# Graph passes of a four-layer graph network: norm operands in PSUM, the residual on another engine, and a new order of the attention's turning

## What was changed

In both graph passes the norm's scale and shift and the two triangular masks are copied into PSUM once and read from there; the two PSUM banks that they take held the turned weights, which now go through three tiles in SBUF. In the second graph pass the inner norm is done by two fused VectorE operations instead of one ScalarE and two VectorE operations, the ReLU goes from VectorE to ScalarE, and the residual add from VectorE to GpSimd. The normalised and masked attention is written by one fused operation for each unit instead of by two for a group, and PE transposes it after the first unit's projections of its own group instead of at the end of the group before. A weight's transposing, rounding and low part are placed in three successive units. At the start of the kernel the first rows and the first matrix are loaded ahead of all else from two queues, and the clearing of the value tiles goes from VectorE to GpSimd.

The diff, cut to its core:

```diff
...
+            def first(queue, parts):
+                for j in parts:
+                    queue.dma_start(self.xa[0][32 * j:32 * j + 32, :, :], spread(first_rows)[0, j]).then_inc(self.s_xa[0], 16)
+                self.load_matrix(queue, 0, first_mat, True, parts)
             @block.sync
             def _(sp):
-                self.load(sp, first_mats, first_turned)
+                first(sp, (0, 1))
+            @block.scalar
+            def _(act):
+                first(act, (2, 3))
...
-                for b in range(2):
-                    nc.vector.memset(self.v2[b][:, :, :, :], 0.0).then_inc(c_zero, 1)
...
-                rows_in(0, 0)
+                shared.load_matrix(sp, 1, me.mats[1], True)
                 rows_in(1, 1)
+                shared.load_matrix(sp, 3, me.mats[3], False)
...
+                if me.k == 0 and g == 0:
+                    nc.gpsimd.memset(v2[g][:, :, :, :], 0.0).then_inc(shared.c_v2, 1)
...
-                for step in range(KT):
-                    weight_high(me, step, w_bank(step))
...
+                if me.k == 0 and pos == 6:
+                    act.wait_ge(shared.c_v2, 2)
...
-        gain = a.sb("gain", [P, D])
-        shift = a.sb("shift", [P, D])
+        wt = [a.sb(f"wt{b}", [P, D]) for b in range(3)]
...
-        attn = a.sb("attn", [P, UNITS, NODES])
...
-        ps_w = [a.ps(f"ps_w{b}", [P, 512]) for b in range(2)]
+        ps_gain = a.ps("ps_gain", [P, 512])
+        ps_shift = a.ps("ps_shift", [P, 512])
+        held = ps_gain[:, D:].rearrange("p (j c) -> p j c", j=2)
...
-        def next_step(i, s):
-            j = (i - groups + 2) * UNITS + s if isinstance(i, int) else -1
-            return () if j < 0 else (7, 8) if j == 7 else (j,)
+        UNIT_OF_STEP = (3, 4, 5, *range(units - 8, units - 2))
+        def steps_at(i, s, later):
+            if not isinstance(i, int):
+                return ()
+            return tuple(j for j, n in enumerate(UNIT_OF_STEP) if n + later == i * UNITS + s)
...
             def rstd(n, b, eps, at, ready, ve, rs):
                 if inside(n, units):
                     pool.wait_ge(ready, n + 1)
-                    if ends:
-                        nc.gpsimd.tensor_tensor(ln[b][:, at + 4:at + 5], ln[b][:, at:at + 1], minus[:, :], ALU.mult).then_inc(ve, 1)
                     nc.gpsimd.tensor_tensor(ln[b][:, at + 2:at + 3], ln[b][:, at + 1:at + 2], eps[:, :], ALU.add).then_inc(ve, 1)
-                    pool.wait_ge(ve, (n + 1) * (2 if ends else 1))
+                    pool.wait_ge(ve, n + 1)
                     nc.gpsimd.tensor_tensor(ln[b][:, at + 3:at + 4], ln[b][:, at + 2:at + 3], mhalf[:, :], ALU.pow).then_inc(rs, 1)
-                    if ends:
-                        pool.wait_ge(rs, 2 * n + 1)
-                        nc.gpsimd.tensor_tensor(ln[b][:, at + 4:at + 5], ln[b][:, at + 4:at + 5], ln[b][:, at + 3:at + 4],
-                                                ALU.mult).then_inc(rs, 1)
+            def outer_norm(n, b):
+                if inside(n, units) and ends:
+                    rstd(n, b, epst, 17, dve_mv2, pool_ve2, pool_rs2)
+                    nc.gpsimd.tensor_tensor(ln[b][:, 21:22], ln[b][:, 17:18], minus[:, :], ALU.mult).then_inc(pool_nb2, 1)
+                    pool.wait_ge(pool_rs2, n + 1)
+                    pool.wait_ge(pool_nb2, 2 * n + 1)
+                    nc.gpsimd.tensor_tensor(ln[b][:, 21:22], ln[b][:, 21:22], ln[b][:, 20:21], ALU.mult).then_inc(pool_nb2, 1)
+            def inner_norm(n, b):
+                rstd(n, b, epsi, 6, dve_mv, pool_ve, pool_rs)
+            def add_rows(n, count, b):
+                if inside(n, units) and ends:
+                    pool.wait_ge(s_xr[b], 16 * (count + 1))
+                    pool.wait_ge(act_z, n + 1)
+                    nc.gpsimd.tensor_tensor(c3[b][:, :], c3[b][:, :], xr[b][:, :], ALU.add).then_inc(pool_res, 1)
...
-                    if ends:
-                        rstd(n - 4, s % 2, epst, 17, dve_mv2, pool_ve2, pool_rs2)
+                    outer_norm(n - 4, s % 2)
+                    add_rows(n - 3, pair * 4 + 2 * par + (s - 3) // 2, (s - 1) % 2)
...
-                    rstd(n - 1, (s - 1) % 2, epsi, 6, dve_mv, pool_ve, pool_rs)
+                    inner_norm(n - 1, (s - 1) % 2)
...
-                    if isinstance(n, int) and n == 0:
-                        attention_T(0)
-                    if s == 3:
-                        attention_T(i + 1)
+                    if s == 0:
+                        attention_T(i)
...
-                nc.scalar.activation(nxt.W[m][:, 0, t, :], ps_w[step % 2][:, :D], ACT.Copy).then_inc(act_w, 1)
+                nc.scalar.activation(nxt.W[m][:, 0, t, :], wt[step % 3][:, :], ACT.Copy).then_inc(act_w, 1)
...
             def relu(n, count, b):
-                if inside(n, units) and not ends:
-                    act.wait_ge(dve_o, n + 1)
+                if not inside(n, units):
+                    return
+                act.wait_ge(dve_o, n + 1)
+                if ends:
+                    if counted(n - 1):
+                        act.wait_ge(act_y, n - 1)
+                    nc.scalar.activation(c3[b][:, :], c2[b][:, :], ACT.Relu).then_inc(act_z, 1)
+                else:
                     if counted(16 * count):
                         act.wait_ge(s_out[b], 16 * count)
                     nc.scalar.activation(yo[b][:, :], c2[b][:, :], ACT.Relu).then_inc(act_y, 1)
-            def standardise(n, b):
-                if inside(n, units) and ends:
-                    act.wait_ge(pool_rs, 2 * (n + 1))
-                    if counted(n - 1):
-                        act.wait_ge(dve_g, n - 1)
-                    nc.scalar.activation(c1[b][:, :], c0[b][:, :], ACT.Identity, bias=ln[b][:, 10:11],
-                                         scale=ln[b][:, 9:10]).then_inc(act_z, 1)
...
                     left_right(n, b, RIGHT)
-                    for step in next_step(i, s):
+                    for step in steps_at(i, s, 1):
                         weight_high(step)
-                    standardise(n - 2, b)
                     normed(n - 4, pair * 4 + 2 * par + s // 2 - 2, b)
+                    relu(n - 2, pair * 4 + 2 * par + s // 2 - 1, b)
                     if ends:
                         act.wait_ge(pe_h, 3 * n + 3)
                         act.wait_ge(dve_dg, i + 1)
@@ -1384,34 +1407,30 @@
                             act.wait_ge(dve_c, n - 1)
                         nc.scalar.activation(hs[b][:, :], ps_h[SELF][:, :D], ACT.Copy,
                                              scale=diag[par][:, s:s + 1]).then_inc(act_h, 1)
-                    relu(n - 2, pair * 4 + 2 * par + s // 2 - 1, b)
-                    if isinstance(n, int) and n == 0:
-                        attention(0, 0, 2)
-                    if s == 3:
-                        attention(i + 1, 1 - par, 2)
+                    if s == 0:
+                        attention(i, par, 2)
...
             def weight_turned(step):
                 m, t = divmod(step, KT)
                 dve.wait_ge(s_raw[m], shared.loads[m])
-                if step >= 2:
-                    dve.wait_ge(dve_w, nxt.w_base + step - 1)
-                nc.vector.transpose(ps_w[step % 2][:, :D], blocks(raw[m])[:, :, 32 * t:32 * t + 32]).then_inc(dve_wt, 1)
+                if step >= 3:
+                    dve.wait_ge(dve_w, nxt.w_base + step - 2)
+                nc.vector.transpose(wt[step % 3][:, :], blocks(raw[m])[:, :, 32 * t:32 * t + 32]).then_inc(dve_wt, 1)
...
-                    nc.vector.tensor_tensor(attn[:, :, :], u4[:, :, :], st[:, 5, :].unsqueeze(2).to_broadcast([P, UNITS, NODES]),
-                                            ALU.mult).then_inc(dve_attn, 1)
-                    dve.wait_ge(dve_attn, g + 1)
-                    if counted(g):
                         dve.wait_ge(pe_a, g)
-                    nc.vector.tensor_tensor(wide[:, :, :, :], attn[:, :, :].unsqueeze(2).to_broadcast([P, UNITS, 2, NODES]),
-                                            halves[:, :, :].unsqueeze(1).to_broadcast([P, UNITS, 2, NODES]),
-                                            ALU.mult).then_inc(dve_wide, 1)
+                    for u in range(UNITS):
+                        i = nc.vector.scalar_tensor_tensor(out=wide[:, u, :, :],
+                                                           in0=u4[:, u, :].unsqueeze(1).to_broadcast([P, 2, NODES]),
+                                                           scalar=st[:, 5, u:u + 1], in1=held, op0=ALU.mult, op1=ALU.mult)
+                    i.then_inc(dve_wide, 1)
...
-            def inner_norm(n, count, b):
+            def inner_norm(n, b):
                 if not inside(n, units):
                     return
-                if ends:
-                    dve.wait_ge(act_z, n + 1)
-                    nc.vector.tensor_tensor(c2[b][:, :], c1[b][:, :], gain[:, :], ALU.mult).then_inc(dve_g, 1)
-                    dve.wait_ge(dve_g, n + 1)
```

(122 more changed lines are left out.)

67 lines of the change are left out of this document (31 added, 36 removed).

## The computation

```python
x = _layernorm(x + L0(x, adj, adj))      # 12 heads, scores = q k^T / sqrt(384) + 2 adj, softmax, @ Wo.T + bo
x = _layernorm(x + L1(x, adj))           # 12 heads, q k^T / sqrt(32) + beta adj, masked where adj == 0
x = _layernorm(x + L2(x, adj))           # two graph layers, below
x = _layernorm(x + L3(x, adj))           # as L0, with the bias adj once
# x: (128, 64, 384) f32, adj: (128, 64, 64) f32

def layer(h, params):                    # L2, twice, each with its own weights
    wl, b_l, ws, b_s, wr, b_r, g, beta = params
    u = jnp.einsum('bid,bjd->bij', h, h) / temper
    a = jax.nn.softmax(u, axis=-1)
    delta = a * adjacency_matrix
    attn = delta / (jnp.sum(delta, axis=-1, keepdims=True) + 1e-10)
    hl = h @ wl.T + b_l
    hs = h @ ws.T + b_s
    hr = h @ wr.T + b_r
    diag_a = jnp.diagonal(attn, axis1=1, axis2=2)
    ctx = jnp.einsum('bij,bjd->bid', attn * upper, hl) + diag_a[..., None] * hs + jnp.einsum('bij,bjd->bid', attn * lower, hr)
    mean = ctx.mean(-1, keepdims=True)
    var = ctx.var(-1, keepdims=True)
    o = (ctx - mean) / jnp.sqrt(var + LN_EPS) * g + beta
    return (jax.nn.relu(o), None)
```

## The kernel as it stood

| | us |
|---|---|
| median of 3 runs | 2723.12 |
| lowest to highest | 2722.36 to 2725.31 |
| profiled execution, time | 2726.38 |
| profiled execution, span | 2724.7 |
| busy in the span: PE | 2481.2 (91%) |
| VectorE (DVE) | 2141.1 (79%) |
| GpSimd (POOL) | 1973.6 (72%) |
| ScalarE (ACT) | 1614.8 (59%) |
| first graph pass, `l_hs` first to last | 1192.5 to 1589.1 |
| second graph pass, `l_hs` first to last | 1611.1 to 2098.9 |

### One profiled run, no edit

One profiled execution on the slowest core, in us unless ns is written; L12 is line 12 of the kernel. 1 busy time (PEld: TensorE's weight loads), 2 busy tenths in 40 slices (PEclk: granted clock), 3 DMA queues, 4 the chain that ended last, 5 costly groups with the idle time before them and its releaser, 6 DMA issues. The chain is left out here.

```text
span 2724.7 us, 65081 instructions
## 1 busy us (share of the span) xinstructions
PE 2481.2 (91%) x21554; PEld 2121.9 (78%) x21554; DVE 2141.1 (79%) x3539; ACT 1614.8 (59%) x3414; POOL 1973.6 (72%) x2189
## 2 busy tenths in 40 slices
PE   6999999987999999769999979988985899999997
PEld 4888888876877777658888867777774788888886
DVE  4777777774888888868888868888887487878776
ACT  4666766664666556534454446655654566666665
POOL 3888888883777777756666657777775488888886
PEclk9999999997999999879999989999997999999998
DMA  7223232314333333252332253433331322322211
GB/s 131 63 68 73 68 71 68 73 44 78 89 77 78 78 76 78 61 102 68 75 70 65 63 103 81 92 79 79 81 88 50 63 75 67 73 67 66 63 50 50
DMA packets 320602, 200.71 MB, mean 74 GB/s; under 512 B 243426, under 2 KB 320484, under 8 KB 320484
## 3 DMA queue, kind: packets, MB, share of 16 engines
q1 hardware_dynamic: 320484, 199.21, 31.7%
HBM read 136.22 MB, written 62.91 MB: 73 GB/s over the span
## 5 line engine op out<-in xcount | busy, mean ns | idle before, releaser
L476 PE MATMUL l_ps_p<-xT,w 128*128 128x512 f32 x2304 | 593.6, 404 | 71.8 <-POOL xT L399 23.8
L476 PEld LDWEIGHTS l_ps_p<-xT,w 128*128 128x128 f32 x2304 | 425.5, 191 | 167.6 <-issue 42.9
L416 POOL TENSOR_TENSOR l_pr<-l_sc,l_st 128x768 f32<-128x768 f32 x192 | 286.7, 1493 | 176.5 <-DVE l_st L810 176.5
L820 DVE TENSOR_REDUCE l_st<-l_pr 128x12 f32<-128x768 f32 x192 | 182.8, 952 | 242.2 <-ACT l_pr L687 242.2
L1245 PE MATMUL l_ps_h<-second,xT 128*128 128x384 f32 x1728 | 352.4, 356 | 14.5 <-ACT l_hs L1385 13.9
L374 POOL TENSOR_TENSOR v<-v,l_bvs 128x768 f32<-128x768 f32 x192 | 359.9, 1874 | 0.0
L1245 PEld LDWEIGHTS l_ps_h<-second,xT 128*128 128x128 f32 x1728 | 319.8, 200 | 45.7 <-issue 25.8
L1327 ACT ACTIVATE l_hlr<-l_ps_h 64x384 f32<-64x384 f32 x512 | 248.5, 485 | 159.1 <-PE l_ps_h L1245 151.7
L1172 POOL TENSOR_TENSOR l_hlr<-l_hlr,l_sides 128x768 f32<-128x768 f32 x128 | 249.3, 1948 | 124.8 <-ACT l_hlr L1327 121.8
L1245 PE MATMUL l_ps_h<-w,xT 128*128 128x384 f32 x1728 | 324.9, 342 | 2.4 <-DVE l_hs L1479 2.4
L1245 PEld LDWEIGHTS l_ps_h<-w,xT 128*128 128x128 f32 x1728 | 299.6, 189 | 32.6 <-DVE l_hs L1479 21.9
(11 more groups left out here) (143 smaller groups left out, 4765.9 us busy)
## 6 DMA issues: line engine op xcount, KB each, us to landing
rows<-l_yo SPq DMA_DIRECT2D x256, 192.0 KB, 1.9
xa<-rows SPq DMA_DIRECT2D x256, 192.0 KB, 4.3
l_xr<-rows SPq DMA_DIRECT2D x192, 192.0 KB, 2.4
xa<-in_x SPq DMA_DIRECT2D x64, 192.0 KB, 4.3
l_xr<-in_x SPq DMA_DIRECT2D x64, 192.0 KB, 2.4
out<-l_yo SPq DMA_DIRECT2D x64, 192.0 KB, 1.9
l_edge<-in_adj SPq DMA_DIRECT2D x80, 128.0 KB, 2.3
raw<-in_L_gnn_Wq SPq DMA_DIRECT2D x12, 144.0 KB, 5.1
```

What stands on the lines that cost most here:

```text
L416: nc.gpsimd.tensor_tensor(pr[b][:, :, :], sc[b][:, :, :], st[b][:, 0, :].unsqueeze(2).to_broadcast([P, HEADS, NODES]), ALU.subtract).then_ ...
L476: last = nc.tensor.matmul(bank[:, :], W[m][:, l, t, o * P:(o + 1) * P], rows[:, r, t, :], start=c + t == 0, stop=c == 2 and t == KT - 1)
```

## Timing with the edit

Faster: a run takes 3.6% less time than it did.

The changed kernel takes 2626.66 us (2625.21 to 2628.18) against 2724.22 us for the kernel before on the same chip: a ratio of 0.9641, 95% interval 0.9624 to 0.9658. That is 98 us faster, where 76 were forecast.

What follows compares the result with a forecast made beforehand. PE's own work was taken to bound both graph passes, once VectorE's lateness in the second was removed. Terms: 58 + 10 + 8 = 76 us, so 2723 - 76 = 2647 us, range 2625 to 2685.

Steps and rivals of the forecast that it cites:

- The largest term: Second graph pass: a unit of 128 rows falls from 7.50 to 6.6 us, 0.9 us x 64 = 58 us.
- PE's wait for the wide tile vanishes since the transposes move: Second graph pass: transposes placed behind the next unit's projections should remove 24.3 us of PE's idle time in 300 us.
- VectorE is late because it is busy 6.45 us a unit: Second graph pass: VectorE, busy 258 of 300 us, writes the wide tile late; its shift add takes 1366 ns.
- VectorE's time: Second graph pass: two fused steps of at most some 0.7 us bring VectorE from 6.45 to 5.8 us a unit or less.
- GpSimd as the limit, the strongest way to the other side: Second graph pass: GpSimd with the residual add limits at some 7.9 us a unit, about 2741 us; slower given 0.05.
- 58 + 5 us: Second graph pass: 58 us from shorter units, about 5 us from spreading the weight steps at its end.
- the unit, taken at 6.6: Second graph pass: PE's own work is 6.25 plus one matmul, about 6.45 us; 6.6 us was taken for a unit.
- the end of the pass, priced at 5: End of the second graph pass: PE idles 14 of 80 us; spreading the weight steps gives back about 5 us.
- The start was priced at 8: Kernel start: rows loaded first on two queues bring the first projection, at 23.79 us, forward by about 8 us.
- The first graph pass was priced at 5: End of the first graph pass: spreading the weight steps gives back, by estimate, 5 us.

## Review

### Why the prediction was right in its direction and range, and where its steps missed

The forecast was 2647 us, between 2625 and 2685; the kernel took 2626.66 against 2724.22 us. The direction is right and the time lies at the low edge of the range. The size was forecast as 76 us and is 98. The largest term was the second graph pass falling to PE's own work, and it did fall there; the way in which it was to get there was half wrong.

**The cause of the measured outcome.** 84 of 100.5 us come from the second graph pass, where a unit of 128 rows fell from 7.50 to 6.44 us, PE's own work. What held PE before was VectorE's in-order queue: it reached late what PE needed next. Two sides of the change brought it forward. The one is shorter operations: scale, shift and masks read from PSUM, and the wide tile, the normalised and masked attention, written in fused steps. The other is the inner norm without ScalarE's step and VectorE's new order. Each has somewhat over half by itself. Lengths of that pass (64 units), all from profiles:

| second graph pass | inner norm with ScalarE's step, old order | inner norm on VectorE, new order |
|---|---|---|
| scale and shift from SBUF | 487.8 us (before) | 432.3 us |
| scale and shift from PSUM | 460.5 us | 401.1 us |

All four have the residual on VectorE; the right column has the fused wide tile and spread weight steps too (without these two, 436.8 us with the operands in SBUF), and the attention's transposes moved, which alone gave nothing. The changed kernel has 399.0. With the old norm and order, the operands in PSUM are worth 27 us and the fused wide tile another 22 (438.8 us): 49 us by shorter operations alone, and the kernel took 2674.16 us. With the operands in SBUF and the wide tile in two operations, the new norm and order are worth 51 us (487.8 to 436.8), and the kernel took 2663.34. The whole is 89, so the two sides overlap in part. In the new structure the operands in PSUM are worth 31 us, or 23 with the residual on GpSimd (422.4 to 399.0).

**"PE's wait for the wide tile vanishes since the transposes move."** This step failed, though the wait did vanish. With the transposes moved and nothing else changed, the kernel took 2725.9 us (ratio 1.0006, 0.9997 to 1.0016): in place of the 24.3 us of waits in 300 us, PE waited 14.5 us for the transposed rows at the products and 13.3 at the projections. With all changed but the transposes left in their old place it took 2629.26 us, and PE was busy for all of 300 us. The wait named the place where PE met a late VectorE; giving the tile more time left VectorE as late for the next one.

**"VectorE is late because it is busy 6.45 us a unit."** Half right. Its work was stretched: with scale and shift in PSUM the shift add of the old kernel fell from 1366 to 554 ns and the kernel to 2693.95 us. But a kernel with the new norm and order and with VectorE just as busy (6.38 us a unit) took 2663.34 us, and there PE waited for nothing that VectorE releases itself (19.2 us for GpSimd's side biases). So at the same load the structure decides too, and the prediction gave it no price. In the old structure VectorE did the whole tail of unit n - 3 (two norm steps, residual, statistics) in one chain behind the context of unit n - 1, and it could begin only when ScalarE had standardised the tile. In the new one VectorE does the inner norm of unit n - 2 ahead of that context and needs no full-size step of another engine for it, and only the residual and the statistics of n - 3 stand behind. The diff also moves the transposing of the next rows one unit earlier, and these rows are what PE waited longest for when the attention's transposes alone were moved. Which of these three, the shorter chain, the order or the earlier rows, has the 51 us was not separated.

**VectorE's time.** Forecast 5.8 us a unit or less, measured 214.15 us over 46.6 units = 4.60. The gain multiply (772 ns) was left out of the sum, the shift step came to 615 ns, and the wide tile to 4 x 332 ns a group of four units instead of 1540 + 1018.

**GpSimd as the limit, the strongest way to the other side.** It did not come. The add took 1011 ns as priced, but GpSimd is at 5.91 us a unit, not 6.4, since its neighbours got shorter: the side biases from 2000 to 1848 ns, and the 128x1 power, two a unit, from 672 to 548. The operands in PSUM are what kept it away: with scale, shift and masks read from SBUF again the changed kernel took 2653.64 us, GpSimd was busy 289 of 300 us (6.49 us a unit), and PE waited only for its side biases (15.2 us). Moving the residual was worth nothing beside operands in PSUM (2626.84 us with it back on VectorE) and 9 us beside operands in SBUF (2662.96 against 2653.64). The price of this way was also added up wrong: 6.4 us of work and 1.65 of idle time are 8.05, not 7.9, which makes 35 us and about 2750, not 26 and 2741.

**The terms of the sum.** The second graph pass was priced at 58 + 5 us and gave 84. Some 10 of the missing 21 are the unit, taken at 6.6 where PE's own work was the floor and was reached: it was put at about 6.45, though 6.25 and one matmul of 0.14 are 6.39, and measured 6.44; 1.06 x 64 = 68. The other part is the end of the pass, priced at 5 and worth about 16: waits of the projections for ScalarE, 13.9 us in all, stood there before, beside 5.2 for the wide tile, and are gone. The line of the kernel before, 1990 to 2110:

```profile
PE l_ps_h L1245 <- ACT l_hs L1385: 13.9, 6, 3.2
```

Putting the weight steps back in the changed kernel costs 8 us in all and brings back 2.7 us of these waits, while the old norm and order with the operands in PSUM and the fused wide tile still have 13.6; so they hang on the old structure as much as on the steps. The start was priced at 8 and gave 7.4. The first graph pass was priced at 5, for the spread weight steps, and gave 4.8, but that is luck: with the steps put back this stretch was 412.4 us against 411.5, so that they have about 1 us of it. What has the rest stays open. The stretch behind the second graph pass, 4.5 us shorter, was not forecast, and it varies by more than that between the profiles (626.2 to 632.0 us).

**Why the operand's place matters.** In the kernel before one shift add took 2.09 us, from 1855.24 to 1857.33, and a GpSimd operation of 2.17 us began just before it:

```profile
1855.24 2.09 DVE L1512 TENSOR_TENSOR l_c<-l_c,l_shift 128x384 f32<-128x384 f32 x1
```

```profile
1854.74 2.17 POOL L1172 TENSOR_TENSOR l_hlr<-l_hlr,l_sides 128x768 f32<-128x768 f32 x1
```

It ended 0.42 us after GpSimd's. With one operand in PSUM the same add takes 554 ns on the mean. The Trainium skill says this of the hardware, in "SBUF — State Buffer", section "Who interferes with whom": a VectorE instruction with two SBUF inputs contends with a GpSimd instruction that reads SBUF, for a pair of ports that is an exclusive lock, whereas one with at most one SBUF input, outside the two-port modes, does not. The trace agrees: the shift step takes 1366 against 554 ns in the old structure and 1285 against 615 in the new.

### What to carry to other kernels

A wait in the profile names the engine that is late, not the step to move: before giving a late tile more time, look at what its engine does in front of it, and expect the wait on the next tile if nothing is taken from there. Look at the chain and the order of an in-order queue and not only at its load: at the same 6.4 us a unit on VectorE, a shorter chain, a new order and rows transposed earlier gave 51 us together. Where VectorE and GpSimd work side by side, a constant operand copied once into PSUM made VectorE's steps over 384 elements up to 0.8 us shorter; and when the limiting engine has its floor in the profile (here PE's 6.44 us a unit), price the gain down to that floor and over the whole pass, its end included.

### What the runs showed of the hardware

Contention moves on when it is taken from one step. With scale and shift in PSUM the residual step, still with two operands in SBUF, went from 707 to 967 ns, and the operation that writes the wide tile from 1018 to 2266 ns, while the one before it fell from 1540 to 425. It moves even when no VectorE instruction is touched: with only the attention's transposes and their copy moved, these three steps took 1138, 1656 and 425 ns. GpSimd pays too: with scale, shift and masks of the changed kernel moved back to SBUF, and none of its own instructions touched, its busy time rose from 5.91 to 6.49 us a unit. Tiny operations can be caught too: with the residual on VectorE in the changed kernel, the 128x4 multiply for the diagonal took 1632 ns on the mean:

```profile
L1475 DVE TENSOR_TENSOR l_diag<-l_st 128x4 f32<-128x4 f32 x12 | 19.6, 1632 | 0.4
```

It took 211 ns in the changed kernel in the same stretch. So a step's mean in one kernel, here the 707 ns of the residual step, is no price for it in another where GpSimd works at other times.
